# Products of a gated scan kept in PSUM, and the last scatters moved into the next stage

## The diff under test

In stage A, `kb` now lies in the tile `aa`, `kv` takes the PSUM bank of v, and `wk` the bank of k. The running sum `cs` has a tile per chunk, so that the copy into `total` is gone and the carry is read from the tile's own last column. The banks of k and v are handed back to TensorE after the scan and after wkv, and no longer after the first reader.

In the tail of stage A, the ranks come ahead of the last output product and `place` ahead of the last `residual`, and two scatter jobs are reordered; the sixteen scatters of the last step go out in stage C, where VectorE works out the tiles at the same time. In stage C the expert order is transposed and read as soon as it is known, ahead of the lists; `slot` is numbered in the setup, one iota is replaced by memsets on VectorE, another comes later, and the check of tiles that share tokens comes after the first tiles' operands.

```diff
-                who, m, v = (k_biased, kv_ready, r_sig)[PROJ[dc].index(q0)], 4, dc + 1
+                who, m, v = (scan, wkv_ready, r_sig)[PROJ[dc].index(q0)], 4, dc + 1
...
-            output(B, 0)
             ranks(B, 0)
+            output(B, 0)
...
             def chunk_k(b, s, dc):
                 act.wait_ge(proj_done, cnt(b, s, 12, 3 * dc + 1))
-                wait(act, kv_ready, cnt(b, s, 4, dc))
-                nc.scalar.activation(kb[:], bank(s, PROJ[dc][0]), ACT.Identity,
+                wait(act, s_ready, cnt(b, s, 4, dc - 1))
+                nc.scalar.activation(aa[:, dc % 2, :], bank(s, PROJ[dc][0]), ACT.Identity,
...
+            scatter(B, -3, 11, 16)
+            scatter(B, -2, 0, 6)
             rstd(b_var, vab, h2_ready, rsb, b_rstd, B, -1)
-            scatter(B, -3, 11, 16)
-            scatter(B, -2, 0, 16)
-            scatter(B, -1, 0, 16)
+            scatter(B, -2, 6, 16)
...
             def chunk(b, s, dc):
-                u = dc % 2
+                kb, kv, wk = aa[:, dc % 2, :], bank(s, PROJ[dc][1]), bank(s, PROJ[dc][0])
...
-                V.scalar_tensor_tensor(out=kv[:], in0=bank(s, PROJ[dc][1]), scalar=bias[:, 1, dc:dc + 1],
-                                       in1=kb[:], op0=ALU.add, op1=ALU.mult).then_inc(kv_ready, 1)
+                V.scalar_tensor_tensor(out=kv, in0=kv, scalar=bias[:, 1, dc:dc + 1],
+                                       in1=kb, op0=ALU.add, op1=ALU.mult).then_inc(kv_ready, 1)
...
-                    V.tensor_copy(cs[:, 0:1], total[:, dc:dc + 1]).then_inc(carry, 1)
+                    V.tensor_copy(cs[:, dc, 0:1], cs[:, dc, TT:TT + 1]).then_inc(carry, 1)
...
-                V.scalar_tensor_tensor(out=wk[:], in0=kv[:], scalar=gs[:, dc, s:s + 1],
+                V.scalar_tensor_tensor(out=wk, in0=kv, scalar=gs[:, dc, s:s + 1],
                                        in1=pw[:, dc, :], op0=ALU.mult, op1=ALU.mult).then_inc(wk_ready, 1)
...
-                V.tensor_tensor_scan(cs[:, 1:TT + 1], ones[:, 0:1].to_broadcast([P, TT]), wk[:],
-                                     cs[:, 0:1], ALU.mult, ALU.add).then_inc(scan, 1)
+                V.tensor_tensor_scan(cs[:, dc, 1:TT + 1], ones[:, 0:1].to_broadcast([P, TT]), wk,
+                                     cs[:, dc, 0:1], ALU.mult, ALU.add).then_inc(scan, 1)
                 dve.wait_ge(scan, cnt(b, s, 4, dc + 1))
-                V.tensor_copy(total[:, dc:dc + 1], cs[:, TT:TT + 1]).then_inc(totaled, 1)
-                wait(dve, s_ready, cnt(b, s, 4, dc - 1))
-                V.scalar_tensor_tensor(out=aa[:, u, :], in0=kv[:], scalar=tfc[:, dc:dc + 1],
-                                       in1=cs[:, 0:TT], op0=ALU.mult, op1=ALU.add).then_inc(wkv_ready, 1)
+                V.scalar_tensor_tensor(out=aa[:, dc % 2, :], in0=kv, scalar=tfc[:, dc:dc + 1],
+                                       in1=cs[:, dc, 0:TT], op0=ALU.mult, op1=ALU.add).then_inc(wkv_ready, 1)
...
+            place(B, -2)
             residual(B, -1)
-            place(B, -2)
...
# stage C, GpSimd
+            for i in range(sidx.shape[2]):
+                nc.gpsimd.indirect_dma_start(
+                    out=list_d, out_offset=bass.IndirectOffsetOnAxis(ap=sidx[:, 1, i:i + 1], axis=0),
+                    in_=pairs[:, 1, i, :], in_offset=None).then_inc(placed, 16)
             list_rows = list_d.rearrange("(r n) c -> r (n c)", n=P)
             pool.wait_ge(listed, 1)
+            pool.wait_ge(placed, 16 * sidx.shape[2])
...
# stage C, TensorE
+            pe.wait_ge(listed, 1)
+            for c in range(COLS):
+                last = nc.tensor.transpose(ps[0:1, 4 + c // 4, c % 4 * P:(c % 4 + 1) * P], eidx[:, c:c + 1], ident[:])
+            last.then_inc(t_done, 1)
             pe.wait_ge(l_in, 16 * COLS)
...
             pe.wait_ge(t_exp, 1)
-            pe.wait_ge(t_must, 1)
...
# stage C, VectorE
                 V.tensor_copy(rowu[:], row[:]).then_inc(listed, 1)
+                pair = odd[:].rearrange("p (n two) -> p n two", two=2)
+                V.memset(pair[:, :, 0:1], 0.0)
+                link(V.memset(pair[:, :, 1:2], 1.0 * P))
+                dve.wait_ge(t_done, 1)
+                V.tensor_copy(eord[:], flat(2)[0:1, :]).then_inc(t_exp, 1)
```

More of the change, by code:

```diff
@@ L145, in build @@
         first_entry = whole.enter_context(nc.sbuf_tensor("first_entry", [P, GE], F32))
+        slot = whole.enter_context(nc.sbuf_tensor("slot", [P, COLS], U32))
+        sidx = whole.enter_context(nc.sbuf_tensor("sidx", [P, 2, TJ * G * 2], U32))
+        pairs = whole.enter_context(nc.sbuf_tensor("pairs", [P, 2, TJ * G * 2, 2], F32))
         with nc.cleanup_on_exit():
@@ L155, in stage_a @@
     ps, ident, base, first_entry = L["ps"], L["ident"], L["base"], L["first_entry"]
+    sidx, pairs = L["sidx"], L["pairs"]
     xf, mod_d, h2g_d, list_d, wsp_d = L["xf"], L["mod_d"], L["h2g_d"], L["list_d"], L["wsp_d"]
@@ L177, in stage_a @@
         gs = sb("gs", [P, KC, 4])
-        cs = sb("cs", [P, TT + 1])
-        total = sb("total", [P, KC])
-        kb = sb("kb", [P, TT])
+        cs = sb("cs", [P, KC, TT + 1])
         sg = sb("sg", [P, 2, TT])
-        kv = sb("kv", [P, TT])
-        wk = sb("wk", [P, TT])
         aa = sb("aa", [P, 2, TT])
@@ L189, in stage_a @@
         shigh = sb("shigh", [P, 2, C], F32R)
-        sidx = sb("sidx", [P, 2, R * 2], U32)
-        pairs = sb("pairs", [P, 2, R * 2, 2])
         rws = sb("rws", [P, KC, GE])
@@ L255, in stage_a @@
         g_nm = sem("g_nm")
-        totaled = sem("totaled")
         x_split = sem("x_split")
@@ L526, in _ @@
                     step(b, s, False)
+            ranks(B, 0)
             output(B, 0)
-            ranks(B, 0)
             back(B, 0)
@@ L736, in _ @@
                     step(b, s, False)
+            scatter(B, -3, 11, 16)
+            scatter(B, -2, 0, 6)
             rstd(b_var, vab, h2_ready, rsb, b_rstd, B, -1)
-            scatter(B, -3, 11, 16)
-            scatter(B, -2, 0, 16)
-            scatter(B, -1, 0, 16)
+            scatter(B, -2, 6, 16)
             pool.wait_ge(scattered[0], 2 * B * 16 * 16)
-            pool.wait_ge(scattered[1], 2 * B * 16 * 16)
+            pool.wait_ge(scattered[1], (2 * B - 1) * 16 * 16)
         @block.vector
@@ L803, in chunk @@
             def chunk(b, s, dc):
-                u = dc % 2
+                kb, kv, wk = aa[:, dc % 2, :], bank(s, PROJ[dc][1]), bank(s, PROJ[dc][0])
                 dve.wait_ge(k_biased, cnt(b, s, 4, dc + 1))
                 dve.wait_ge(proj_done, cnt(b, s, 12, 3 * dc + 2))
-                wait(dve, wkv_ready, cnt(b, s, 4, dc))
-                V.scalar_tensor_tensor(out=kv[:], in0=bank(s, PROJ[dc][1]), scalar=bias[:, 1, dc:dc + 1],
-                                       in1=kb[:], op0=ALU.add, op1=ALU.mult).then_inc(kv_ready, 1)
-                wait(dve, wkv_ready, cnt(b, s, 4, dc))
-                wait(dve, totaled, cnt(b, s, 4, dc))
+                V.scalar_tensor_tensor(out=kv, in0=kv, scalar=bias[:, 1, dc:dc + 1],
+                                       in1=kb, op0=ALU.add, op1=ALU.mult).then_inc(kv_ready, 1)
+                wait(dve, wkv_ready, cnt(b, s - 1, 4, dc + 1))
                 if s == 0:
-                    V.memset(cs[:, 0:1], 0.0).then_inc(carry, 1)
+                    V.memset(cs[:, dc, 0:1], 0.0).then_inc(carry, 1)
                 else:
-                    V.tensor_copy(cs[:, 0:1], total[:, dc:dc + 1]).then_inc(carry, 1)
+                    V.tensor_copy(cs[:, dc, 0:1], cs[:, dc, TT:TT + 1]).then_inc(carry, 1)
                 dve.wait_ge(kv_ready, cnt(b, s, 4, dc + 1))
-                wait(dve, scan, cnt(b, s, 4, dc))
-                V.scalar_tensor_tensor(out=wk[:], in0=kv[:], scalar=gs[:, dc, s:s + 1],
+                V.scalar_tensor_tensor(out=wk, in0=kv, scalar=gs[:, dc, s:s + 1],
                                        in1=pw[:, dc, :], op0=ALU.mult, op1=ALU.mult).then_inc(wk_ready, 1)
@@ L958, in setup @@
     ps, ident = L["ps"], L["ident"]
-    names = ("xin", "hb", "wTh", "wTl", "pw", "gs", "kb", "kv", "wk", "h2", "rws", "iota", "ones", "tri",
+    names = ("xin", "hb", "wTh", "wTl", "pw", "gs", "cs", "h2", "rws", "iota", "ones", "tri",
              "oneb", "bias", "tdc", "tfc", "gmc", "btc", "half", "hit", "h2T", "pairs", "mod", "aa", "sg")
-    (xin, hb, wTh, wTl, pw, gs, kb, kv, wk, h2, rws, iota, ones, tri,
+    (xin, hb, wTh, wTl, pw, gs, cs, h2, rws, iota, ones, tri,
      oneb, bias, tdc, tfc, gmc, btc, half, hit, h2T, pairs, mod, aa, sg) = (A[n] for n in names)
@@ L968, in setup @@
     tdn = sg[:, 0, KC * B:KC * B + KC]
-    mrow = [mod[0:B, i, :] for i in range(5)] + [kb[0:B, :]]
+    mrow = [mod[0:B, i, :] for i in range(5)] + [cs[0:B, 0, 0:C]]
     ORDER = (SA, CA1, GA, SB, CB1, GBH)
@@ L1023, in _ @@
                 g.iota(t[:], [[L["N"], GE]], base=0, channel_multiplier=0, allow_small_or_imprecise_dtypes=True)
+            g.iota(L["slot"][:], [[P, L["COLS"]]], base=0, channel_multiplier=1)
```

(43 more changed lines are left out.)

## The program it belongs to

```python
h = layernorm(x) * (1 + ca) + sa
xn = layernorm(h) * ln_gamma + ln_beta
k, v, r = xn @ Wk, xn @ Wv, xn @ Wr
kv = k * v
csum = cumsum(kv * td ** t, axis=1)              # td = sigmoid(time_decay), t = position
wkv = tf * kv + td * shifted(csum)               # tf = sigmoid(time_first)
x = x + ga * ((sigmoid(r) * wkv) @ Wo)
h = layernorm(x) * (1 + cb) + sb
# for each of two groups: softmax(h @ router), top 2 of 32 experts,
# (silu(h @ wg) * (h @ wu)) @ wd, weighted and added to the token
x = x + gb * (moe0(h) + moe1(h)) / 2
```

## Where the time went without the edit

| what | us |
|---|---|
| median of 3 runs | 5099.27 (5093.23 to 5112.04) |
| profiled execution: its time, its span | 5084.64, 5082.9 |
| from 600 to 900: PE, DVE, ACT, POOL busy | 280.8, 293.7, 126.0, 226.1 |
| from 900 to 1200: PE, DVE, ACT, POOL busy | 279.9, 292.7, 126.0, 227.0 |
| from 1950 to 2000: PE, DVE, POOL busy | 0.0, 12.8, 27.3 |
| last place of stage A done (L917, VectorE) | 1950.5 |
| list gather of stage C begins (L1258, GpSimd) | 1992.57 |
| lists landed, transposes begin | 2000.41 |
| first weights of stage C: issued, duration | 2009.62, 18.38 |
| first matmul of stage C (L1286) | 2028.13 |

### Its profile

One profiled execution on the slowest core, in us unless ns is written; L12 is line 12 of the kernel. 1 busy time (PEld: TensorE's weight loads), 2 busy tenths in 40 slices (PEclk: granted clock), 3 DMA queues, 4 the chain that ended last, 5 costly groups with the idle time before them and its releaser, 6 DMA issues.

```text
span 5082.9 us, 89076 instructions
## 1 busy us (share of the span) xinstructions
PE 4608.2 (91%) x22649; PEld 3806.4 (75%) x22649; DVE 3209.4 (63%) x6155; ACT 1634.6 (32%) x4045; POOL 2901.9 (57%) x2301
## 2 busy tenths in 40 slices
PE   6999899999999982888888888998999999999998
PEld 4877777777778772767767776777788888888886
DVE  6999999999999993444444443454444444444443
ACT  2344444444434440222222322332222222222222
POOL 2577777777777774444444444454455555555554
PEclk8999999999999995999999998999999999999999
DMA  6545455555545453899999999998899999898887
GB/s 227 183 156 184 154 180 162 168 166 173 173 149 186 157 161 126 287 314 295 285 305 317 303 270 297 297 313 263 257 243 250 246 227 262 238 242 216 224 224 190
DMA packets 413885, 1152.42 MB, mean 227 GB/s; under 512 B 57057, under 2 KB 57058, under 8 KB 394930
## 3 DMA queue, kind: packets, MB, share of 16 engines
q0 software_dynamic: 182512, 454.27, 37.4%
q1 hardware_dynamic: 189634, 544.27, 30.5%
q10 hardware_dynamic: 41472, 151.01, 7.9%
HBM read 719.35 MB, written 463.57 MB: 233 GB/s over the span
## 4 chain that ended last, share of the span: by engine, by line
PE 33%; DMA 20%; issue 4%; POOL 2%; DVE 1%; POOLq 1%; SPq 0%; DVEq 0%; ACT 0%; ACTq 0%
DMA out<-c_yo,c_idx 19%; PE ps L1286 10%; PE ps L1288 9%; PE ps L1287 9%; PE ps L1295 3%; PE ps L1314 1%; POOL out L1277 1%; POOL c_xg L1246 1%; DVE c_yo L1530 1%; POOLq L1269 0%; DMA c_wt<-wsp_d 0%; DVE c_xl L1518 0%; DMA wsp_d<-c_stg 0%; DVE c_hTl L1523 0%; POOL c_lists L1258 0%
## 5 line engine op out<-in xcount | busy, mean ns | idle before, releaser
L1277 POOL DMA_INDIRECT out<-c_yo,c_idx x576 | 917.6, 1593 | 1075.5 <-DMA out<-c_yo,c_idx 592.9
L1286 PE MATMUL ps<-c_wt,c_xh 128*128 128x512 f32 x2304 | 966.3, 419 | 40.9 <-issue 22.6
L1288 PE MATMUL ps<-c_wt,c_xl 128*128 128x512 f32 x2304 | 910.4, 395 | 0.0
L1287 PE MATMUL ps<-c_wt,c_xh 128*128 128x512 f32 x2304 | 906.4, 393 | 0.0
L1530 DVE SCALAR_TENSOR_TENSOR c_yo<-ps,c_wc,c_xg 128x512 f32<-128x512 f32 x576 | 432.5, 751 | 707.9 <-DMA out<-c_yo,c_idx 444.6
L1246 POOL DMA_INDIRECT c_xg<-h2g_d,c_idx x576 | 573.2, 995 | 508.9 <-DVE c_yo L1530 396.5
L1514 DVE TENSOR_TENSOR c_hh<-ps,c_sil 128x256 f32<-128x256 f32 x576 | 244.0, 424 | 842.8 <-ACT c_sil L1366 788.7
L431 PE MATMUL ps<-xTh,wTh 128*128 128x512 f32 x1536 | 625.9, 407 | 106.1 <-DVE xTl L800 91.1
L1371 ACT CAST c_xh<-ps 128x512 fp32r<-128x512 f32 x576 | 337.7, 586 | 1101.9 <-PE ps L1295 1037.1
L693 POOL DMA_INDIRECT list_d<-pairs,sidx x512 | 568.2, 1110 | 213.9 <-issue 132.5
L1286 PE MATMUL ps<-c_wt,c_hTh 128*128 128x512 f32 x1152 | 468.7, 407 | 168.6 <-DVE c_hTl L1523 159.6
(11 more groups left out here) (196 smaller groups left out, 8074.7 us busy)
## 6 DMA issues: line engine op xcount, KB each, us to landing
c_wt<-wsp_d SPq DMA_DIRECT2D x69, 2048.0 KB
c_wt<-wsp_d SPq DMA_DIRECT2D x69, 1024.0 KB
sraw<-wex SPq DMA_DIRECT2D x194, 256.0 KB
wsp_d<-shigh SPq DMA_DIRECT2D x192, 256.0 KB
wsp_d<-sraw SPq DMA_DIRECT2D x192, 256.0 KB
c_stg<-wex ACTq DMA_DIRECT2D x96, 512.0 KB
wsp_d<-c_sgh ACTq DMA_DIRECT2D x96, 512.0 KB
wsp_d<-c_stg ACTq DMA_DIRECT2D x96, 512.0 KB
```

Source lines behind the costliest of these rows:

```text
L1277: nc.gpsimd.indirect_dma_start(out=out, out_offset=bass.IndirectOffsetOnAxis(ap=idx[:, n:n + 1], axis=0), in_=yo[:, n % 4, :], in_offset=N ...
L1286: nc.tensor.matmul(o, lh, rh, start=first, stop=False)
L1287: nc.tensor.matmul(o, lh, rl, start=False, stop=False)
L1288: return nc.tensor.matmul(o, ll, rh, start=False, stop=last)
```

## A guess before measuring

VectorE was taken to set the first stage's pace, the gain capped by TensorE's 39 us of waiting per 600. With 90 us from that stage and 30 between stages, it predicted 4980 us, between 4940 and 5035.

## Measured

The kernel now needs 1.7% less time.

The kernel takes 5018.08 us (median of 4 runs, 5001.55 to 5022.74), against 5098.25 us before: 0.983 of the time, with a 95% interval of 0.980 to 0.986. That is 80 us less, inside the range of 4940 to 5035 us. The profiled execution has a span of 5016.6 us.

A forecast was written before the change was run, and what follows sets the result against it.

The forecast's parts named there:

- products with both inputs in SBUF wait behind GpSimd: First stage, VectorE: two such operations take 1480 and 1109 ns against 740 to 750; one PSUM input frees 46 us in 600.
- the figure forecast: VectorE, 600 to 1200 us: busy time falls from 586 to 533 us, below TensorE's 561, including 6.5 us from the dropped copy.
- 30 of its 39 us of waiting per 600 us: First stage: TensorE's 39 us of waiting caps the gain; 30 counted as gained, or 90 us over 1800 us.
- The longer-held banks cost a little: First stage, before the back transposes: banks held longer take a little of the gain, as does excess moving to remaining SBUF operations.
- Forecast were 30 us: Between the stages: last place near 1950.5, scatters hide the slot search, first matmul near 1998 instead of 2028, 30 us.
- that stage unchanged: Tile stage: the prediction said the tile stage itself stays, so it counted no gain there.
- The 2028 us: Start of the tile stage before the change: first matmul taken at 2028, to come near 1998 after it.
- The gap of 8 us between the stages: Before the change it follows the sixteen last scatters (1951.2 to 1971.1 us); afterwards it was to follow the last place.
- The way to slower: Waits only move to other SBUF operations, held banks stop TensorE 3 us in 32 steps: 5165 us; slower 0.03.

## Review

### Why the prediction was right, and where a step missed

**The main cause.** The kernel became 80 us faster (0.983, 0.980 to 0.986) by two parts that add up. The larger one is that VectorE no longer waits behind GpSimd in two of its products: with the new chunk alone (kv and wk in PSUM, a running sum per chunk) the kernel took 0.9888 of the time, 57 us less (39 to 75). The other is a shorter change of stages: with the new tail alone (last scatters in the tile stage, experts' order read early) it took 0.9931, 35 us less (25 to 45). The product of both, 0.9820, lies in the interval of the whole change.

**Why the chunk is faster: right.** The prediction said that products with both inputs in SBUF wait behind GpSimd, and that one input in PSUM frees them. From 600 to 1200 us the wkv product went from 1480 to 751 ns and the wk product from 1109 to 759, and VectorE's busy time from 586 to 533 us, the figure forecast. That the excess was a wait behind GpSimd, the traces show. In the kernel before, from 100 to 1800 us, 39 wkv products met no elementwise product of GpSimd's and took 743 ns in the mean; 81 met one and took 1847. In the kernel after, 94 met none and 28 met one, and both kinds took 750 to 751. Two of them in the kernel before:

```profile
1017.37 0.74 DVE L827 SCALAR_TENSOR_TENSOR aa<-kv,tfc,cs 128x512 f32<-128x512 f32 x1
...
1021.18 2.53 DVE L827 SCALAR_TENSOR_TENSOR aa<-kv,tfc,cs 128x512 f32<-128x512 f32 x1
```

and GpSimd's product, in the way of the second:

```profile
1021.87 1.28 POOL L661 TENSOR_TENSOR sg<-sg,aa 128x512 f32<-128x512 f32 x1
```

With only the chunk put back the two products took 1320 and 1098 ns. In a kernel that moved wk to SBUF, handed k's bank back early and projected r of chunk 1 ahead of its k and v, the scan, whose other input is a broadcast column in SBUF, went from 1280 to 1678 ns, and the kernel took 0.9877 of before's time in place of 0.9833; with r moved ahead and nothing else changed it took 0.9826. The Trainium skill ("SBUF — State Buffer", section "SBUF: two separate sides") says that VectorE, in operations with two SBUF inputs (against GpSimd instructions that read SBUF) or in a mode that uses two ports, and GpSimd take a shared pair of ports as an exclusive lock; the trace agrees, with those numbers.

**What it was worth: the step that missed.** The prediction let TensorE lose 30 of its 39 us of waiting per 600 us, that is 90 us in the stage; the chunk brought 57. TensorE's idle time from 100 to 1800 us shows why:

| kernel | VectorE busy, us | TensorE idle, us |
|---|---|---|
| before | 1647.5 | 119.9 |
| before, with the new tail alone | 1598.0 | 112.2 |
| before, with the new chunk alone | 1537.6 | 77.2 |
| after (three profiles) | 1537.4, 1545.0, 1611.1 | 82.5, 77.5, 76.0 |
| after, without the vaf product | 1489.5 | 75.6 |
| after, back transposes later | 1548.8 | 80.3 |

Idle is 1700 less TensorE's busy time. With the new chunk 30 to 44 us of it went, about a third, not three quarters. Between the first profile of the kernel after and that of before, the wait for xTl fell from 85.3 to 23.1 us, and the wait for h at the back transposes (of h, for the router) from 19.0 to 5.9. But 25.5 us of waits for the scan arose at the same transposes, where k's bank is now held longer, and 9.6 us for the copies of their results (h2T) behind them. "The longer-held banks cost a little" was the mis-sized term: the forecast left 9 us per 600, 26 in 1700, for these banks and for excess that moves elsewhere, and 76 to 82.5 stayed. These waits can't simply be taken away: with the transposes one projection later, 22.4 us of them left that place, 34.4 us came up at other jobs in held banks, and the kernel was slower (0.9849 against 0.9822 beside it). Nor does a faster VectorE remove them: without the small product that adds eps to the first norm's variance (vaf), VectorE was busy for 48 to 122 us less, and TensorE idled as long. In the profile with 1611.1 us it was this product's waits that had grown (3646 ns in the mean, against 2254 in the first profile), and TensorE idled no longer for it: VectorE's busy time can hold waits that cost TensorE nothing. How short the stage could be with no held bank stays open. The idle time that went is less than 57 us; TensorE's clock, in the last section, probably gave a part of the rest.

**The tail: right in total, in part by luck.** Forecast were 30 us, all of them behind the last place (the last numbering of tokens for the lists); measured were 35. In the two profiles the way from the last xTl to the first matmul of the tile stage became 24.5 us shorter (122.9 less 98.4). Of these, 9.4 lie ahead of the last place, where ranks and place now come earlier, which the forecast did not count, and only 15.1 behind it. The three waits for weights inside the tile stage, 3.42, 3.54 and 5.16 us, are gone as well, though the prediction had that stage unchanged. The 2028 us taken for the first matmul of the tile stage was the second tile's, the first being at 2018.19, so 10 of the 30 us were not there to be gained; the chain of waits shows only what lies on it. That the sum came out is luck to this extent. The gap of 8 us between the stages was mostly not the last scatters' landing: their packets were through by 1972 us, and the profile does not name what lasted until 1979. VectorE now starts 1.9 us after the last place. Against this, the landings of scatters, list gather and token gather each took 5 to 7 us while the weights were loading; the list gather's had taken 2.75 us before, with nothing else on the queues. No run here takes the weights away, so that they are the reason is not shown.

**The way to slower** did not come: the stalls did not simply move to other SBUF products. Of the first norm's two products, which kept both inputs in SBUF, one rose from 1311 to 1385 ns and the other fell from 1243 to 1027.

### What to carry to other kernels

Where VectorE and GpSimd share the work, look for equal operations with unequal means: the excess over the shortest row is at most what moving one operand to PSUM can free, and only where the next engine waits for it does it shorten the kernel. Then look at what holding the bank delays: a cap by the second engine's idle time is a ceiling, and here a third of it was reached. And where one stage follows another, issue the transfers that need nothing of the late work (here the weights) first, and expect small gathers beside them to land later, as they did here (7.27 us in place of 2.75).

### What was not expected of the hardware

**A tiny product can wait through a whole run of GpSimd's.** In the kernel after, VectorE's timeline shows a product of 128x4 elements:

```profile
1019.63 8.63 DVE L760 TENSOR_SCALAR vaf<-mvf 128x4 f32<-128x4 f32 x1
```

and GpSimd's, in the same stretch, seven products back to back:

```profile
1019.48 1.29 POOL L680 TENSOR_TENSOR sTl<-sg,sTh 128x512 fp32r<-128x512 f32 x1
1020.71 1.29 POOL L658 TENSOR_TENSOR sg<-sg,aa 128x512 f32<-128x512 f32 x1
...
1026.96 1.27 POOL L673 TENSOR_TENSOR sraw<-sraw,shigh 128x512 fp32r<-128x512 f32 x1
```

VectorE did not get in between any two of them; it ended at 1028.26, with the run (1028.23).

**A wait of TensorE can cost more than its length.** In the kernel before TensorE waited 5.93 us for xTl until 1037.62. Busy times by stretch, the granted clock third from the end:

```profile
1024.00:1030.00 6.00, 6.00 (x31) 4.98 (x31) 5.97 (x9) 2.42 (x5) 5.98 (x6) 1.00 0.09 12
...
1036.00:1044.00 8.00, 6.38 (x17) 5.02 (x18) 7.96 (x19) 1.47 (x3) 6.26 (x6) 0.57 0.75 231
1044.00:1052.00 8.00, 8.00 (x36) 6.58 (x35) 7.55 (x30) 3.26 (x8) 5.13 (x5) 1.00 0.13 46
```

and TensorE's timeline:

```profile
1037.62 0.79 PE L431 MATMUL ps<-xTh,wTh 128*128 128x512 f32 x1 [5.93 <-DVE xTl L800]
1038.21 0.63 PE L432 MATMUL ps<-xTl,wTh 128*128 128x512 f32 x1
1038.64 0.63 PE L433 MATMUL ps<-xTh,wTl 128*128 128x512 f32 x1
...
1044.46 0.39 PE L431 MATMUL ps<-xTh,wTh 128*128 128x512 f32 x1
1044.68 0.39 PE L432 MATMUL ps<-xTl,wTh 128*128 128x512 f32 x1
```

Behind the wait the clock stood near its half level, 1.2 of 2.4 GHz, and a matmul took 0.63 us in place of 0.39. One matmul followed the other after 0.43 us in place of 0.23, and the thirteenth began 5.29 us after the first, where twelve steps of 0.23 make 2.8: some 2.5 us, by this estimate, on top of the 5.93. The prediction counted waits at their length alone.

In all runs of the kernel before the mean granted clock was 0.948 to 0.958, and with the new chunk alone 0.959 to 0.964. In the first stage, from 100 to 1800 us, it was 0.97 in the profile of the kernel before and 0.95 in that with the new tail alone; both have the old chunk, yet the last xTl ended at 1895.28 in one and at 1926.74 us in the other. In the seven profiles of kernels with kv and wk in PSUM it was 0.98 or 0.99, and the last xTl ended between 1836 and 1867 us. So a part of the 57 us is probably the clock's; how much was not separated.
